# Two attentions in turns of two batches: the loop over the middle turns written out

**Profile.** The page is one execution under the profiler, slowest core; times in us unless marked ns, Lnnn a source line. Parts: engine busy times, 40 slices in busy tenths (PEclk is TensorE's granted clock), DMA queues, the critical chain, the costliest instruction groups (busy, mean ns, idle before and its releaser), DMA issues. The chain is left out here.

```text
span 978.8 us, 22404 instructions
## 1 busy us (share of the span) xinstructions
PE 788.2 (81%) x6789; PEld 357.6 (37%) x6789; DVE 723.2 (74%) x1374; ACT 596.9 (61%) x1161; POOL 323.0 (33%) x623
## 2 busy tenths in 40 slices
PE   2088998888888888889743289999998799999994
PEld 1044554444444444445322023333333233333332
DVE  3175777796868878596636589898979599899952
ACT  1135776566666666657532067777777578777882
POOL 3234544455444545545342010131313031313120
PEclk9579999999999999999886569999999799999997
DMA  4422512425233242502043030303030203030000
GB/s 128 116 75 72 129 27 60 115 67 125 61 79 85 58 123 67 124 9 58 10 94 97 15 72 3 73 13 73 14 73 13 73 12 74 13 73 13 3 13 11
DMA packets 52014, 59.14 MB, mean 60 GB/s; under 512 B 9062, under 2 KB 43830, under 8 KB 51894
## 3 DMA queue, kind: packets, MB, share of 16 engines
q1 hardware_dynamic: 51420, 57.31, 23.7%
q10 hardware_dynamic: 480, 0.39, 0.1%
HBM read 29.48 MB, written 27.30 MB: 58 GB/s over the span
## 5 line engine op out<-in xcount | busy, mean ns | idle before, releaser
L953 DVE TENSOR_REDUCE nm<-work 128x2 f32<-128x1024 f32 (+4 forms) x608 | 504.7, 878 | 109.3 <-PE work L691 62.7
L853 ACT ACTIVATE E<-st 128x512 f32<-128x512 f32 (+1 forms) x864 | 445.4, 585 | 166.1 <-PE st L710 87.7
L735 PE MATMUL pv<-E,vpad 128*32 128x256 f32 x2048 | 166.2, 398 | 2.3 <-ACT E L853 0.6
L689 PE MATMUL work<-kk,qpad 98*128 98x256 bf16 (+3 forms) x512 | 139.2, 311 | 29.8 <-DMA kk<-k_scr 15.4
L682 PE MATMUL work<-kk,qpad 50*128 50x512 bf16 x512 | 118.0, 410 | 34.3 <-DVE nm L953 19.6
L716 PE MATMUL st<-qpad,kk 101*128 101x256 bf16 (+3 forms) x512 | 120.3, 308 | 24.9 <-DMA qpad<-mT 14.8
L1112 POOL TENSOR_SCALAR_AFFINE_SELECT E<-E 128x512 f32<-128x512 f32 x128 | 81.8, 639 | 157.0 <-ACT E L853 156.6
L710 PE MATMUL st<-qpad,kk 53*128 53x512 bf16 x512 | 126.3, 393 | 6.1 <-DMA qpad<-mT 4.1
L744 PE MATMUL pv<-E,vpad 128*32 128x512 f32 (+3 forms) x1024 | 98.2, 456 | 11.3 <-POOL E L1112 8.8
L691 PE MATMUL work<-tri_sb,id 128*128 128x128 bf16 x512 | 99.4, 224 | 0.0
L1127 POOL CAST nms<-nm 128x16 bf16<-128x16 f32 x64 | 13.0, 204 | 210.2 <-DVE nm L953 210.2
(11 more groups left out here) (134 smaller groups left out, 862.3 us busy)
## 6 DMA issues: line engine op xcount, KB each, us to landing
q_scr<-parts SPq DMA_DIRECT2D x192, 64.0 KB, 2.0
k_scr<-parts SPq DMA_DIRECT2D x192, 64.0 KB, 2.0
qpad<-q_scr SPq DMA_DIRECT2D x64, 192.0 KB, 4.2
kk<-k_scr SPq DMA_DIRECT2D x16, 384.0 KB, 6.6
kk<-k_scr SPq DMA_DIRECT2D x32, 192.0 KB, 5.1
x_all<-x SPq DMA_DIRECT2D x8, 256.0 KB, 5.7
out<-x_all SPq DMA_DIRECT2D x8, 256.0 KB, 2.4
qpad<-mT SPq DMA_DIRECT2D x64, 6.0 KB
```

Of the source, the lines that this page charges most:

```text
L689: mm = nc.tensor.matmul(o, qpad[0:MAX_ROW, par, c, h, i * 128:(i + 1) * 128], kk[0:MAX_ROW, par, p * S:p * S + keys], start=True, stop=False)
L735: mm = nc.tensor.matmul(pv[32 * h:32 * h + VW, cut], vpad[:, par, kb, 4 * c + h, :], E[:, kb, h, cut], start=(kb == 0 and step.use == 0), ...
L853: nc.scalar.activation(E[:, kb, heads[0]:heads[-1] + 1, 0:queries], src, ACT.Exp, scale=SCALE).then_inc(g["exp_done"], 1)
L953: nc.vector.tensor_reduce(dst, src, AX.X, ALU.max, negate=True).then_inc(g["max_done"], 1)
```

**Old kernel.**

| What | Before |
|---|---|
| median of three runs | 972.36 us (970.45 to 976.28) |
| the profiled execution, its own time | 980.54 us |
| its span in the trace | 978.8 us |
| TensorE matmul busy | 788.2 us (81%) |
| VectorE busy | 723.2 us (74%) |
| ScalarE busy | 596.9 us (61%) |
| GpSimd busy | 323.0 us (33%) |
| largest shares of the chain that ended last, by engine | PE 20%, DVE 9%, issue 9% |
| instruction transfers (two queues) | 62 packets, 1.02 MB; 52 packets, 0.43 MB |

**Task.**

```python
x = x + layernorm(causal_attention(layernorm(x)))      # projections, softmax per head, projection
x = x + layernorm(class_attention(layernorm(x)))

# class_attention: a token's class comes from its query's cosine with g, over all batches
sim = (qg_n * q_n).sum(-1).mean(-1)
sim = (sim - sim.min()) / (sim.max() - sim.min())
pos = sim > 0.9                      # each token attends to the registers and to its own class
x_pos, x_neg = masked_attn(pos), masked_attn(~pos)
reg_out = (x_pos[:, :REG] + x_neg[:, :REG]) * 0.5
tok_out = where(pos, x_pos[:, REG:], x_neg[:, REG:])
```

**Modification.** The hardware loop over turns 1 and 2 becomes a Python loop, so the code of both turns is emitted, for each engine and in both attentions. In the emitted code the turn is a number: the values that are waited for and the batch numbers in addresses are constants, and no register, comparison or jump is left there. The work, its order on each engine and its tiles are unchanged. `TURNS` is 4.

```diff
@@ -637,7 +637,7 @@
                     if between:
                         between()
                 part_work(first.at(0))
-                with eng.Fori(1, TURNS - 1) as turn:
+                for turn in range(1, TURNS - 1):
                     part_work(middle.at(turn, 1))
                 part_work(last.at(TURNS - 1))
                 part_work(after.at(TURNS - 1))
```

**Predicted.** Away from the jumps it took the kernel to be bound by the mesh of TensorE, VectorE and ScalarE. From 972.4 us it took 10 for the second attention's jump and 1 for the first's: about 961.5 us, range 955 to 968.

**After the run.** The kernel now needs 1.3% less time.

With the middle turns written out the kernel takes 963.28 us (median of four runs, 959.17 to 969.38); the kernel before, run beside it, takes 974.32 us (970.45 to 977.92). The ratio is 0.9874, with a 95% interval of 0.9833 to 0.9914, so the kernel became faster, by 11.0 us by the medians. The profiled execution after has a span of 963.5 us.

The account below looks back on a forecast made before the run.

Parts of the forecast that it names:

- Where the gain would come from: Second attention, crossing from turn 1 to turn 2: without the jump back, 9 to 10.4 us go, all on the path.
- Why the engine stood: Second attention, score step after the jump: TensorE's 2.85 and 3.58 us of idle time read as its stream fetched anew.
- The price of slower matmuls: Second attention, behind the jump: counted within the bias additions' spacing, 58.9 us over the jump, 48.5 to 50 without it.
- The first attention, 0 to 2 us: First attention's crossing: TensorE stands 2.14 us, but other engines are as tight, so 0 to 2 us, 1 in the middle.
- Waits on registers leave no mark: Outside the crossings: waits on a register or a constant leave no mark that can be priced; nothing counted.
- The way to the other side: Inside the turns: engines run out of instructions four times, about 3.5 us each, ending near 977 us; slower given 0.05.
- The total: Whole kernel: 972.4 - 10 - 1, about 961.5 us, range 955 to 968; faster by over 0.5% given 0.83.

Follow-up runs that it names:

- the hint: `hint_back_edge=True` given to the loop over turns 1 and 2, against the kernel before, with loop, jump and registers kept: 980.48 us, ratio 1.0067.

**Why the prediction was right.**

**Where the gain would come from.** The forecast put 10 of 11 us on the jump from the end of turn 1 back to the loop's head in the second attention, at which TensorE had stood 2.85 and 3.58 us with nothing to wait for. That is the main cause. The step of four heads in which the crossing lies took 21.03 us before and 12.42 us with both turns written out, 8.6 us less, and nothing else fell by as much in one place. Written out in the second attention alone, the kernel had a ratio of 0.9884 against 0.9874 for the whole change, with an interval (0.9791 to 0.9978) too wide to measure the share, and the same step took 12.34 us. With the code written out but the turn still in a register, so that 22,364 of 22,404 instructions still ran, the same step took 12.20 us: it was the jump, not the arithmetic on registers.

**Why the engine stood.** The forecast read the idle time as code being fetched. A loop that keeps its jump and has the hint shows no idle time by issue there (12.20 us for the step), and a loop whose head was loaded at the start of a 16 KB piece of code stands once, 3.33 us, instead of twice. The packets of TensorE's code agree: before, one of 16 KB moves in each of the two idle times, 6.4 us together; with the hint none moves from 752 to 860 us. Where the code runs straight on, it is moved without a wait: after the change one such packet moves from 752 to 764 us, with TensorE's matmuls busy for 11.6 of the 12 us and no idle time by issue ahead of the score step.

**The price of slower matmuls.** The forecast took the whole price from the spacing of two batches' bias additions, so that slower matmuls behind the jump were in it. That it counted them was right: the idle time was 6.4 us, the step lost 8.6, and behind the idle time the mean granted TensorE clock was 0.59 of full speed for 6 us, while it stayed at 1.00 with the turns written out. The spacing fell from 58.9 to 48.1 us, 10.7 us, where 9 to 10.4 had been forecast. But that agreement is partly luck: 2 us of the 10.7 are two steps ahead of the jump, which are as short in kernels that keep the loop. The jump's own price was 8.6 us, a little under the forecast.

**The first attention, 0 to 2 us.** The forecast counted 1 us here, since other engines looked as tight as TensorE, which had stood 2.14 us. The term was too small: the step of this crossing fell from 16.66 to 14.29 us, by 2.4. The traces of the other kernels agree: 16.6 to 17.0 us in the four that keep this jump on ScalarE and VectorE, 14.4 and 14.5 us in the two that drop it or hint it. The other engines were tight by the same jump: written out for TensorE alone, the crossing stayed at 16.6 us, with ScalarE standing 2.15 us and VectorE 2.90 us by issue, while three 8 KB packets of code moved on q14. The change took all of these waits away together.

**Waits on registers leave no mark.** The forecast put the registers at nothing, because turns 0 and 3 are already written out. This step was wrong. Two steps of each looped turn in the first attention took 12.4 to 12.7 us with registers, jump or not, and 11.8 us with constants: 2.9 us in all over the two turns. In one of these steps a run of VectorE's instructions that waits for no other engine took 8.47 us with registers and 7.99 with constants. Turns 0 and 3 could not show it, for their work differs from that of the middle turns: the same step takes 10.1 us in turn 0 and 10.7 in turn 3. The times do not settle the registers' size (ratio 0.9912 with registers and no jump, 0.9874 with constants, intervals overlapping).

**The way to the other side.** Engines that run out of instructions in the longer straight code were the rival, at 977 us. This did not happen: after the change no matmul of TensorE has an idle time by issue over 0.9 us ahead of it, and 100 packets of code moved instead of 114.

**The total.** The three terms that the traces show are 8.6, 2.4 and 2.9 us, 13.9 together, where the forecast had 10, 1 and 0. The timed gain was 11.0 us by the medians, and its interval, 8.4 to 16.3 us, holds both sums. That the medians hit 11 is therefore partly luck: one term was forecast too large and two too small. The profiled executions differ by 15.3 us, and single steps scatter by up to 3 us from one execution to the next.

**What to carry to other kernels.**

The hardware loop here, with a long body, was paid for at the jump back, with 8.6 and 2.4 us at its two jumps. In a kernel like it, look for an idle time by issue at the head of the loop's body, and compare the spacing of one recurring instruction over the jump with its spacing elsewhere, step by step, since a wide spacing takes in scatter from other steps (2 us here). Unroll on all engines that stand there, not only on the one that shows it: here ScalarE and VectorE stood as long as TensorE at one of the two jumps (2.15 and 2.90 us with TensorE's jump gone, against its 2.14). Constants in place of registers were worth something by themselves, 0.5 us in a run of 8.5 us of VectorE that waits for no other engine. When the loop has to stay, placing its head at the start of a piece of code took away one idle time of two here, while the hint took both away and the kernel was no faster, with new waits in the code behind the loop.

**What the runs showed of the hardware.**

The number of pieces of code to fetch made up much of the price of the jump: TensorE stood 2.85 and 3.58 us for two 16 KB pieces in a row, and 3.33 us for one. Bulk loads at the same time lengthened it: 6.4 us of idle time with them and 4.9 us without, in one execution of each. With the hint all of that was gone at the jump, TensorE's code queue moved no packet from 752 to 860 us (ten from 763 to 860 us before), and the trace had ScalarE standing for 5.29 us and VectorE for 2.60 us in straight code behind the loop, with a kernel that was not faster (ratio 1.0067, 1.0021 to 1.0113). Waits and addresses worked out from registers cost VectorE 0.5 us in a run of instructions of 8 us (8.47 against 7.99). The longer program moved fewer packets of code than the loop, 100 against 114.
